# Leading chain of a fused diffusion and deformable-convolution kernel: small memsets, the channel mask as a load of its own, a root read from the bank, and gate weights built by GpSimd in six parts

**Profile.** The page is one execution under the profiler, slowest core; times in us unless marked ns, Lnnn a source line. Parts: engine busy times, 40 slices in busy tenths (PEclk is TensorE's granted clock), DMA queues, the critical chain, the costliest instruction groups (busy, mean ns, idle before and its releaser), DMA issues.

```text
span 104.7 us, 2170 instructions; the slowest of 8 cores (103.6 to 104.7 us)
## 1 busy us (share of the span) xinstructions
PE 89.7 (86%) x838; PEld 75.2 (72%) x838; DVE 66.5 (64%) x141; ACT 40.0 (38%) x81; POOL 15.2 (14%) x29
## 2 busy tenths in 40 slices
PE   5998798998979999999897998769899599999610
PEld 3497665996969987787696797658786598896500
DVE  0476996899489999999356501999970766321410
ACT  0423956946255500000324512556974064640100
POOL 5920200003074300000000049300000000000000
PEclk9999999999999999999999999999999999999995
DMA  2888100000000000000000217875554500000130
GB/s 70 146 162 267 59 0 6 0 0 0 3 0 0 0 6 0 0 0 0 0 0 6 58 45 179 216 157 108 101 101 97 98 7 0 6 0 0 38 73 2
DMA packets 6355, 5.27 MB, mean 50 GB/s; under 512 B 2194, under 2 KB 5736, under 8 KB 6344
## 3 DMA queue, kind: packets, MB, share of 16 engines
q1 hardware_dynamic: 5720, 4.27, 18.5%
q0 software_dynamic: 416, 0.75, 2.9%
q10 hardware_dynamic: 208, 0.10, 0.3%
HBM read 4.49 MB, written 0.63 MB: 49 GB/s over the span
## 4 chain that ended last, share of the span: by engine, by line
PE 45%; DVE 26%; ACT 7%; issue 7%; DMA 6%; SPq 3%; DVEq 0%
PE banks L1223 26%; PE banks L1226 20%; DMA const<-const_in 6%; DVE weights L887 3%; DVE prod L808 2%; ACT xT L1075 1%; SPq L483 1%; DVE coef L873 1%; DVE banks L767 1%; DVE xn L598 1%; DVE prod L790 1%; DVE prod L827 1%; DVE masked L895 1%; ACT squares L1099 1%; DVE hats_x L862 1%
## 5 line engine op out<-in xcount | busy, mean ns | idle before, releaser
L1223 PE MATMUL banks<-ones 128*128 128x128 f32 (+1 forms) x96 | 16.8, 327 | 1.1 <-DVE ones L602 1.1
L1223 PEld LDWEIGHTS banks<-ones 128*128 128x128 f32 x96 | 13.2, 209 | 3.6 <-issue 2.4
L1226 PE MATMUL banks<-const,prod 128*128 128x128 f32 x102 | 14.3, 280 | 0.0
L1223 PE MATMUL banks<-turned,sources 112*64 112x96 f32 x192 | 12.2, 256 | 2.3 <-DVE both_T L902 1.3
L1223 PEld LDWEIGHTS banks<-turned,sources 112*64 112x64 f32 x192 | 10.8, 136 | 3.9 <-ACT turned L1116 3.4
L1226 PEld LDWEIGHTS banks<-const,prod 128*128 128x128 f32 x102 | 11.1, 142 | 2.2 <-DVE prod L789 0.7
L1116 ACT ACTIVATE turned<-banks 112x384 f32<-112x384 f32 x24 | 10.1, 489 | 6.6 <-PE banks L1226 6.6
L1223 PE MATMUL banks<-conv_w,xT 128*128 128x192 f32 (+2 forms) x60 | 10.9, 340 | 0.3 <-DVE conv_w L644 0.3
L1223 PEld LDWEIGHTS banks<-conv_w,xT 128*128 128x128 f32 x60 | 9.8, 190 | 1.7 <-DVE conv_w L644 1.1
L1226 PE MATMUL banks<-const,weights 128*112 128x128 f32 x72 | 9.7, 277 | 1.0 <-DVE weights L887 1.0
L887 DVE TENSOR_TENSOR weights<-coef,hats_x 128x1008 f32<-128x1008 f32 (+2 forms) x9 | 9.8, 1085 | 0.3
(11 more groups left out here) (175 smaller groups left out, 147.1 us busy)
## 6 DMA issues: line engine op xcount, KB each, us to landing
sources<-image SPq DMA_DIRECT2D x24, 84.0 KB
sources<-image POOLq DMA_DIRECT2D x8, 84.0 KB, 4.1
const<-const_in SPq DMA_DIRECT2D x1, 384.0 KB, 7.1
const<-const_in SPq DMA_DIRECT2D x1, 320.0 KB, 5.1
image<-xn SPq DMA_DIRECT2D x4, 64.0 KB, 1.7
off_w<-offw_in SPq DMA_DIRECT2D x1, 202.5 KB, 7.2
filt<-filt_in SPq DMA_DIRECT2D x1, 192.0 KB, 6.8
out_dram<-x1b SPq DMA_DIRECT2D x4, 48.0 KB, 1.7
```

Of the source, the lines that this page charges most:

```text
L1223: return pe.matmul(dst, lhsT, rhs, start=start, stop=stop, skip_group_check=True)
L1226: return pe.matmul(dst, data, moved, start=start, stop=stop, is_transpose=True, skip_group_check=True)
```

**Timings so far.**

| what | value |
|---|---|
| time, median of 3 runs | 106.49 us |
| time of the profiled execution | 106.47 us |
| its span, slowest core | 104.7 us (8 cores: 103.6 to 104.7) |
| granted TensorE clock, mean by core | 0.977 to 0.992 |
| TensorE busy | 89.7 us, 86% |
| VectorE busy | 66.5 us, 64% |
| ScalarE busy | 40.0 us, 38% |
| GpSimd busy | 15.2 us, 14% |
| chain that ended last | TensorE 45%, VectorE 26%, ScalarE 7%, issue 7%, DMA 6% |

**Computes.**

```python
def _gn(v, G=32, eps=1e-05):          # 2 channels to a group, over all pixels
    m = mean(v); s = var(v)
    return (v - m) / sqrt(s + eps)

# layer 0, on h = _gn(x)
g  = relu(_bn(_dwconv(h, wg),  g_gamma,  g_beta,  g_mean,  g_var))
g1 = relu(_bn(_dwconv(h, wg1), g1_gamma, g1_beta, g1_mean, g1_var))
gy, gx = _sobel(h)
Dx = 1.0 / (gy * gy / 4.0 + 1.0)
Dy = 1.0 / (gx * gx / 4.0 + 1.0)
D  = 1.0 / (1.0 + 2.0 * 0.2 * Dx + 2.0 * 0.2 * Dy)
for _ in range(5):
    h = D * (c0 * h0 + ...)           # neighbours weighted by g, g1, Dx, Dy
x = x + relu(_bn(h, ...))
x = x + deformable_conv(_gn(x), ...)  # second use of _gn
```

**Change tried.**

- GpSimd no longer loads the fourth strip of the image; ScalarE's queue loads it after the third. GpSimd no longer clears the whole of `xT` (3840 values on each partition) but only the rows outside the image, two strided memsets.
- The mask `same_c` is a constant part of its own, loaded right after the taps. The part with the places is loaded last.
- `t = 2.5 b + 3.5` moves from ScalarE to VectorE. VectorE does the last three instructions of the scales of the batch norm (`bnpa2`) behind the subtraction of the mean, and the variance (`var1`) behind `shw`.
- ScalarE takes the root straight from the bank of the group sum, with the epsilon as its bias. A second, equal product fills another bank, from which VectorE reads variance plus epsilon. This holds for both normalisations.
- GpSimd builds the gate weights in six parts of 320 values per partition, one for each gate and row of taps, in place of two instructions of 960 values on VectorE. TensorE waits for each part.
- The warm-up counts ahead of and behind the first sums go from 4, 8, 6 to 0, 8, 3; a later one goes from 3 to 5. ScalarE presets the bank of the second gate later.

```diff
@@ -76,11 +76,11 @@
 CONST_PARTS = ((0, PLACE["diff"]), (PLACE["diff"], PLACE["smooth"]), (PLACE["smooth"], PLACE["minus"]),
-               (PLACE["minus"], C_MASK), (C_MASK, C_ALL))
-EYE, DIFF, SMOOTH, SHIFTS, PLACES = range(len(CONST_PARTS))
+               (PLACE["minus"], C_MASK), (C_MASK, C_BASE), (C_BASE, C_ALL))
+EYE, DIFF, SMOOTH, SHIFTS, MASK, PLACES = range(len(CONST_PARTS))
 TAPS, BN_VALUES = 2 * 3 * REACH, 4 * 3
 SIDES_OF_C = P // C
-WARM_UP = (4, 8, 6)
+WARM_UP = (0, 8, 3)
@@ -95,19 +95,19 @@
 DVE_PIECES = """
-rows1+0 mean1+0 bnpa+0 rowsq1+0 bnpb+0 var1+0 bnpc+0 shw+0 scale1+0 dif+0 dhalo+0 edges1+0 cells+0 den+0 cells+1 bnout+0 diff+0
+rows1+0 bnpa+0 mean1+0 bnpa2+0 rowsq1+0 bnpb+0 bnpc+0 shw+0 var1+0 scale1+0 dif+0 dhalo+0 edges1+0 t+0 den+0 bnout+0 diff+0
 force+0 dgx+0 coefx+0 px0+0 dgy+0 coefy+0 py0+0 vown+0 prod0+0 seed1+0 px1+0 py1+0 prod1+0 seed2+0 px2+0 py2+0
...
 ACT_PIECES = """
-squares1+0 root1+0 biasc+0 cb0+0 cb1+0 main1+0 gxs+0 gys+0 log+0 exp+0 dcopy+0 gate0+0 pcopy+0 c0+0 init+0 edgec+0 gate1+0
+squares1+0 root1+0 biasc+0 cb0+0 main1+0 gxs+0 gys+0 cb1+0 log+0 exp+0 dcopy+0 gate0+0 pcopy+0 c0+0 init+0 edgec+0 gate1+0
 tF+0 tL+0 tR+0 tC+0 tB+0 tU+0 tO+0 relu+0 squares2+0 root2+0 main2+0 zc+0
...
 PE_PIECES = """
-sum1+0 sq1+0 biasm+0 warm3+0 halo+0 turn+0 gx+0 gy+0 conv0a+0 conv0b+0 conv0+0 conv1a+0 conv1b+0 edge+0 conv1+0 fF+0 fL+0 own+0
+sum1+0 sq1+0 biasm+0 warm5+0 halo+0 turn+0 gx+0 gy+0 conv0a+0 conv0b+0 conv0+0 conv1a+0 conv1b+0 edge+0 conv1+0 fF+0 fL+0 own+0
 stx0+0 fR+0 fC+0 fB+0 sty0+0 fU+0 sto0+0 fO+0 stf1+0 stx1+0 sty1+0 sto1+0 stf2+0 stx2+0 sty2+0 sto2+0 stf3+0 stx3+0
@@ -128,7 +128,7 @@
 FILLS = {"sum1": [("sum1", 0, "dve", "mean1")],
-         "sq1": [("sq1", 1, "dve", "var1")],
+         "sq1": [("sq1", 1, "act", "root1"), ("var1", 7, "dve", "var1")],
          "biasm": [("bias", 2, "act", "biasc")],
@@ -146,7 +146,7 @@
          "sum2": [("sum2", 2, "dve", "mean2")],
-         "sq2": [("sq2", 2, "dve", "var2")],
+         "sq2": [("sq2", 2, "act", "root2"), ("var2", 5, "dve", "var2")],
          "turn2": [("main2", 2, "act", "main2"), ("edges2", 4, "dve", "edges2")],
@@ -237,7 +237,7 @@
         scalars = sb("scalars", [P, 4])
-        one, b_const, log_const, minus_one = (scalars[:, i:i + 1] for i in range(4))
+        one, norm_eps, log_const, minus_one = (scalars[:, i:i + 1] for i in range(4))
         unused = sb("unused", [P, UNUSED])
@@ -278,7 +278,6 @@
         s_x = sem("x_in")
-        s_x_pool = sem("x_in_by_pool")
         s_ones = sem("ones_set")
@@ -289,6 +288,7 @@
         s_far_source = sem("far_sources_in")
+        s_gate_taps = sem("gate_taps_scaled")
         s_conv_w = sem("conv_w_ready")
@@ -304,7 +304,6 @@
         s_square = [sem(f"squares{i}_ready") for i in (1, 2)]
-        s_sd = [sem(f"sd{i}_ready") for i in (1, 2)]
         s_xn = sem("xn_ready")
@@ -485,11 +484,12 @@
             sp.dma_start(taps[:, :], taps_in).then_inc(s_taps, 16)
+            load_const(MASK)
             load_const(EYE)
...
             load_const(SMOOTH)
+            load_const(SHIFTS)
             load_const(PLACES)
-            load_const(SHIFTS)
             sp.dma_start(off_w[:, :, :].rearrange("p a c -> p (a c)"), offw_in).then_inc(s_offw, 16)
@@ -507,6 +507,16 @@
         def _(pool):
+            def conv_weights(g, dh):
+
+                pool.wait_ge(s_gate_taps, 1)
+                pool.wait_ge(s_const[MASK], 16)
+                first = (3 * g + dh) * REACH
+                pool.tensor_tensor(conv_w[:, g, dh, :].rearrange("p (a c) -> p a c", c=C),
+                                   same_c.unsqueeze(1).to_broadcast([P, REACH, C]),
+                                   taps[:, first:first + REACH].unsqueeze(2).to_broadcast([P, REACH, C]), ALU.mult)\
+                    .then_inc(s_conv_w, 1)
+
             def first_own_sums():
@@ -524,15 +534,19 @@
-            load_side(pool, 3, s_x_pool)
             pool.memset(zeros[:, :], 0.0).then_inc(s_zeros, 1)
-            for tile, value in ((one, 1.0), (b_const, 3.5), (log_const, -0.4), (minus_one, -1.0)):
+            for tile, value in ((one, 1.0), (norm_eps, GN_EPS), (log_const, -0.4), (minus_one, -1.0)):
                 ins = pool.memset(tile, value)
             ins.then_inc(s_scalars, 1)
-            pool.memset(xT[:, :, :, :].rearrange("p i d n -> p (i d n)"), 0.0)
+            for dh, outside in ((0, 0), (2, H - 1)):
+                by_side = xT[:, :, dh, :].rearrange("p i (s h) -> p i s h", h=H)
+                pool.memset(by_side[:, :, :, outside:outside + 1], 0.0)
             for at in (0, C + WC, 2 * C + 2 * WC):
...
             ins.then_inc(s_setup, 1)
+            for g in (0, 1):
+                for dh in ROW_ORDER:
+                    conv_weights(g, dh)
             pool.wait_ge(s_offb, 16)
@@ -557,8 +571,7 @@
-                dve.wait_ge(s_x, 16 * (SIDES - 1))
-                dve.wait_ge(s_x_pool, 16)
+                dve.wait_ge(s_x, 16 * SIDES)
                 rows_by_group(image_sums[:, :], x1[:, :]).then_inc(s_rows[0][0], 1)
@@ -582,15 +595,15 @@
-                dve.wait_ge(s_full, full(f"sq{which}"))
-                dve.tensor_scalar(gve[which - 1][:, :], bank(f"sq{which}")[:, 0:GROUPS], GN_EPS, None, ALU.add)\
+                dve.wait_ge(s_full, full(f"var{which}"))
+                dve.tensor_scalar(gve[which - 1][:, :], bank(f"var{which}")[:, 0:GROUPS], GN_EPS, None, ALU.add)\
                    .then_inc(s_dve, 1)
...
                 rstd, tmp = grstd[i][:, :], gtmp[i][:, :]
-                dve.wait_ge(s_sd[i], 1)
+                dve.wait_ge(*emptied(f"sq{which}"))
                 seq(dve.reciprocal(rstd, rstd))
@@ -611,6 +624,10 @@
                 seq(dve.tensor_tensor(shift, scale, scale, ALU.mult))
+
+            def bn_scales_refined():
+
+                scale, shift = bn_scale[:, :], bn_shift[:, :]
                 seq(dve.scalar_tensor_tensor(shift, shift, -0.5, var, ALU.mult, ALU.mult))
@@ -627,22 +644,16 @@
                 of_gate = taps[:, 0:TAPS].rearrange("p (g k) -> p g k", g=2)
-                seq(dve.tensor_tensor(of_gate, of_gate, gate_scale.unsqueeze(2).to_broadcast([P, 2, TAPS // 2]), ALU.mult))
+                dve.tensor_tensor(of_gate, of_gate, gate_scale.unsqueeze(2).to_broadcast([P, 2, TAPS // 2]), ALU.mult)\
+                   .then_inc(s_gate_taps, 1)
...
-                dve.wait_ge(s_const[PLACES], 16)
+                dve.wait_ge(s_const[MASK], 16)
...
                    .then_inc(s_shift_w, 1)
-
-            def conv_weights(g):
-
-                dve.wait_ge(s_const[PLACES], 16)
-                cells, n = conv_w[:, g, :, :].rearrange("p d (a c) -> p (d a) c", c=C), TAPS // 2
-                dve.tensor_tensor(cells, same_c.unsqueeze(1).to_broadcast([P, n, C]),
-                                  taps[:, g * n:(g + 1) * n].unsqueeze(2).to_broadcast([P, n, C]), ALU.mult).then_inc(s_conv_w, 1)
@@ -952,6 +963,11 @@
                     centre(1)
+                elif name == "bnpa2":
+                    bn_scales_refined()
+                elif name == "t":
+                    dve.wait_ge(s_b, 1)
+                    seq(dve.tensor_scalar(t_arr, b_sq, 2.5, 3.5, ALU.mult, ALU.add))
                 elif name == "rows1":
@@ -966,8 +982,6 @@
                     gate_shifts()
-                elif name == "cells":
-                    conv_weights(n)
                 elif name == "bnout":
@@ -987,7 +1001,6 @@
                 elif name == "den":
-                    dve.wait_ge(s_b, n + 1)
                     dve.wait_ge(s_a_sq, n + 1)
@@ -1064,8 +1077,8 @@
-                act.wait_ge(*emptied(f"sq{which}"))
-                act.activation(grstd[which - 1][:, :], gve[which - 1][:, :], ACT.Sqrt).then_inc(s_sd[which - 1], 1)
+                act.wait_ge(s_full, full(f"sq{which}"))
+                act.activation(grstd[which - 1][:, :], bank(f"sq{which}")[:, 0:GROUPS], ACT.Sqrt, bias=norm_eps).then_inc(s_act, 1)
@@ -1134,6 +1147,7 @@
             load_side(act, 2, s_x)
+            load_side(act, 3, s_x)
             act.wait_ge(s_scalars, 1)
@@ -1148,8 +1162,7 @@
                     act.wait_ge(s_full, full("gx"))
-                    seq(act.activation(b_sq, b_sq, ACT.Square, scale=0.5))
-                    act.activation(t_arr, b_sq, ACT.Identity, bias=b_const, scale=2.5).then_inc(s_b, 1)
+                    act.activation(b_sq, b_sq, ACT.Square, scale=0.5).then_inc(s_b, 1)
                 elif name == "gys":
@@ -1586,6 +1599,7 @@
                     group_sum(name, row_squares[i][:, :])
+                    group_sum(f"var{i + 1}", row_squares[i][:, :])
                     if (name, n) == ("sq1", 0):
@@ -1602,9 +1616,9 @@
                 elif name[:4] == "conv":
-                    if name[5:] == "a":
-                        pe.wait_ge(s_conv_w, int(name[4]) + 1)
-                    depthwise(int(name[4]), "ab".find(name[5:]) if name[5:] else 2)
+                    g, i = int(name[4]), "ab".find(name[5:]) if name[5:] else 2
```

(3 more changed lines are left out.)

**Estimate beforehand.** The prediction took one dependent chain, from image in to diffusion coefficients, to bound the kernel where the change acts, with no engine full; 1.2 + 0.7 + 0.5 = 2.4 us off gave 104.1 us, with 103.2 to 105.4 us 8 times in 10.

**After the run.** New time over old: 1.0198, so slower.

The changed kernel takes 108.64 us (median of 4 runs, 108.25 to 108.87) against 106.50 us: the ratio is 1.0198, with a 95% interval of 1.0163 to 1.0233. It was forecast 2.4 us faster and is 2.1 us slower.

A forecast was written before the change was run, and what follows sets the result against it.

The forecast's parts named there:

- The sum of the prediction: Whole kernel: 1.2 + 0.7 + 0.5 = 2.4 us off the dependent chain, a gain that should reach the end.
- The row sum: Image row sum: 1.92 us beside GpSimd's memset, 0.69 us with GpSimd idle; small memsets remove the difference, 1.2 us.
- The wait for the mask: Ahead of the gate shifts: VectorE idles 0.70 us for late constants; mask loaded behind the taps saves 0.7 us.
- `t` on VectorE: Between ScalarE's two squares: t, 0.69 us there, moves to VectorE, whose next product comes some 0.5 us earlier.
- GpSimd's own time: Gate weights: 0.8 to 0.9 us a part, six about 5 us, ending near 13.6 us, ahead of the convolution.
- The strongest way to the other side: Normalisation: GpSimd's weights hold variance or edge copies; image near 14 us, not 10.5, time about 107.8 us; no own chance.
- The chance given to a slower kernel: Whole kernel: slower by over 0.3% was given a chance of 0.06.
- TensorE's clock: TensorE: less warm-up could leave its clock low longer, for a part of the gain; no size or chance given.
- the root: Both normalisations: rearranged root and variance take their places in VectorE's order, giving 0 to 0.2 us in each.

**Why the prediction was wrong.**

**The main cause.** The kernel went from 106.50 to 108.64 us because GpSimd builds the gate weights at the same time as VectorE finishes the normalisation. With the weights given back to VectorE alone, and nothing else, the kernel took 106.30 us; against the kernel before on the same chip that is a ratio of 1.0008 for 1.0198, so the move cost 1.9%, 2.0 us. The sum of the prediction put what the weights on GpSimd cost VectorE at nothing, and this is the step that failed. While GpSimd's six multiplications ran (4.43 us in all), VectorE's instructions with two inputs in SBUF were held, two of them to 0.65 us for 0.19 and 0.20 us and two to 0.96 and 1.07 us for 0.55 us; those with one input in PSUM took what they always take. The Trainium skill, SBUF — State Buffer, section "Who interferes with whom", says that a VectorE instruction with two SBUF inputs contends with a GpSimd instruction that reads SBUF, and that this contention is an exclusive lock. The trace agrees, both ways: on the slowest core two of GpSimd's multiplications ended at 10.83 and 11.51 us and the two held VectorE instructions 0.05 and 0.06 us behind them, and the sixth multiplication, begun while VectorE's `force<-xn` ran, lasted 1.03 us for 0.72 us.

Of the 2.0 us the holds make 1.3 us: with TensorE's clock up on all cores the normalised image came 0.96 us later behind the gate shifts, the first gradient product 0.45 us later behind that, and 0.12 us came back since VectorE builds no weights. The rest, 0.6 to 0.8 us, is at the end of the span and is not explained (see the last part).

**The row sum, 1.2 us expected.** The prediction read 1.92 us beside a memset and 0.69 us without one, and booked the difference. The instruction did shrink, to 0.68 us. It also started 1.2 us later, at 5.27 for 4.09 us, since VectorE waits for the taps first. Got: 0.06 us on the slowest cores of the two kernels. In the kernel before, the small instruction ahead of the row sum, which adds the epsilon to three values, took 2.00 us as well (0.17 us now), and both ended at 6.01 us; which of the two was held the trace does not say. The failing step of this term was to read one core and to take the start as given: on the one shown the taps had landed at 4.0 us, on the other seven of the kernel before at 4.9 to 6.0 us. There the memset held the row sum for 0.4 us at most (1.06 us for 0.68 us). When the row sum was put ahead of the taps (with both harmful parts undone) it began at 3.5 us on most cores, and the kernel still took 106.07 us, not less than the 105.55 us without: TensorE's presets and warm-ups then stood in the way.

**The wait for the mask, 0.7 us expected.** It is gone. But 0.70 us was again one core's; on three of the eight VectorE had waited there at all. From the start of the sum of squares to the gate shifts the kernel before took 1.6 to 2.3 us by core, the changed one 1.3 us.

**`t` on VectorE, 0.5 us expected.** From the first gradient product to the `den` product it takes 2.74 us for 3.09 us where the clock stays up: 0.35 us. The mechanism is right; the size was over.

**GpSimd's own time.** 0.8 to 0.9 us for a part, an end near 13.6 us: measured 0.72 us for five parts and 1.03 us for the sixth, and 13.87 us. Near enough, and beside the point, since the cost fell on VectorE.

**The strongest way to the other side.** The prediction named holds of VectorE by GpSimd as the rival, with the normalised image near 14 us and a time of about 107.8 us. Holds came, with the image at 11.6 us and a time of 108.64 us; but the prediction looked for them at the wrong instructions, the variance and the edge copies. The variance, which reads PSUM, took 0.18 us beside GpSimd as it does alone; the edge copies came only after GpSimd was done. The instructions held were those with two inputs in SBUF. The sign stood in the trace of the kernel before, where GpSimd's one multiplication for a bias also reads SBUF. On its core 0 that fell on one of the two instructions that were held later:

```profile
11.02 0.60 POOL L539 TENSOR_TENSOR off_bias<-const,off_b 128x216 f32<-128x216 f32 x1 [5.04 <-DMA off_b<-offb_in]
11.08 0.60 DVE L597 SCALAR_TENSOR_TENSOR banks<-gtmp,grstd 128x32 f32<-128x32 f32 x1
```

It took 0.64 us on core 3 too, for 0.20 us on the six others, and `force<-xn` took 0.68 us on the slowest core and 1.01 us on core 2, for 0.56 us on five others. The chance given to a slower kernel, 0.06, was far too low.

**TensorE's clock.** The prediction named a clock held low longer by less warm-up, for a part of the gain, and put no number on it. That came, and a fall in the middle came with it, which it did not name.

The late rise: with the new, smaller counts the clock rose only at 9.3 to 10.7 us on 7 of 24 cores (the profiled executions of three kernels), with the old counts at 4.0 to 7.2 us on all 40 of five kernels. Where it rose late, 16 warm-up products took 3.4 to 3.8 us for 2.03 us, and the sum of squares waited for them. With the weights on VectorE, going back to the old counts took the kernel from 106.30 to 105.55 us, 0.7 us.

The fall: the late normalised image left TensorE idle for 1.0 us (11.4 to 12.4 us), and on two of eight cores the granted clock was 0.50, 1.2 GHz, from 15 to 18 us. There the gradient products took 1.95 and 1.91 us for 1.10 and 1.08 us, and these two cores came 1.6 us later than those with neither fall nor late rise. With the idle time filled by four more warm-up products no core fell and the kernel took 107.80 us; with the old warm-up counts one core fell, 107.67 us; with both 107.77 us. Against the kernel before on the same chip these are 1.0140, 1.0136 and 1.0137 for 1.0198. So each of the two mends wins 0.6%, 0.6 us, and both together no more: TensorE's clock is the smaller part of the loss. How the 0.6 us divides between fall and late rise is open; one of the four executions of the changed kernel, at 108.57 us, had no core under a mean granted clock of 0.978, so no fall. The Trainium skill, TensorE: Matmul & The Clock Gate, section "What's actually happening", says that the clock gate goes by how busy TensorE has been recently; the run with the idle time filled agrees. With the weights on VectorE and the new, smaller warm-up counts kept, no core fell in the profiled execution either, and TensorE stood idle for at most 0.4 us there (in one of that kernel's nine other executions one core reads a mean of 0.963, which may be a fall). So the fall hung on the wait that GpSimd caused as well as on the counts.

**The sum.** With weights and warm-ups both undone the kernel took 105.55 us, 0.55% less than before. That is what the memsets, the mask, the root and `t` are worth together: 0.6 us and not 2.4 us. In the span of the slowest core it is 0.9 us (medians 103.5 for 104.4 us); the rest went in the time outside the span, which is 0.25 us longer.

**What to carry to other kernels.**



**What the runs showed of the hardware that was not expected.**

- From the start of the last copy of the output to the end of the span the four kernels whose weights VectorE builds take 4.7 to 4.8 us (medians of the eight cores), the four whose weights GpSimd builds 5.2 to 5.5 us. The stores are the same. It makes about 0.6 us of the loss. The traces show where: each engine closes its program with a DRAIN, and with the weights on GpSimd VectorE's is the last on all 32 cores, 4.8 to 6.0 us behind the start of that copy, while SyncE's, which waits for the stores, comes at 4.1 to 4.7 us. In the other four kernels VectorE's comes at 3.7 to 4.6 us and SyncE's is last on 27 of 32. So it is VectorE that gets to its end later, and not the stores; why is open.
- The measured time less the slowest core's span was 1.79 us for the kernel before (21 runs) and 2.02 to 2.12 us for the changed kernel and its variants, but 1.79 us again for the one with the row sum ahead of the taps. This 0.27 us is open too.
- TensorE's clock can rise late on some cores of an execution and not on others. It rose at 9.3 to 10.7 us on one, four and two of eight cores in the three kernels with the smaller first count, and at 4.0 to 7.2 us on every core of the five others. In all eight kernels the early products of 128 columns start 0.21 us apart ahead of the rise and 0.11 us apart behind it.
- TensorE stood idle for about 1.0 us on all eight cores of the changed kernel, and the clock fell on two of them. What sets those two apart no run shows.
